# A decoder layer on one core: ScalarE's order in the first batch's maxima, and a third score bank in the second batch

### What does this kernel compute?

```python
def attn(x):                                   # 16 heads of width 8
    h_kk = fexp * h_kk + einsum('bhi,bhj->bhij', bkt, kt)     # scanned over the tokens
    h_kv = fexp * h_kv + einsum('bhi,bhj->bhij', bkt, vt)
    qs = cg_solve(h_kk + diag_lamb, qt, 30)
    ot = einsum('bhi,bhij->bhj', qs, h_kv)
    ...                                        # gate, norm per head, output projection

def xattn(x, ctx):                             # 16 heads, 154 keys
    scores = einsum('bhqd,bhkd->bhqk', q, k) * scale
    O = einsum('bhqk,bhkd->bhqd', softmax(scores), v)
    return O @ Wo + bo

def ffn(x):                                    # 16 experts, top 4 of them per token
    hidden = gelu(einsum('bld,efd->blef', x, w1) + b1)
    exp_out = einsum('blef,edf->bled', hidden, w2) + b2
    return sum(w[..., None] * take_along_axis(exp_out, topi), axis=2)

x = layernorm(x + attn(x)); x = layernorm(x + xattn(x, ctx)); x = layernorm(x + ffn(x))
```

### What does the change do?

In the first batch's maxima ScalarE copies replications 4 and 5 before it makes any of the remaining score keys, and makes those two at a time between the copies of replications 6 to 10. TensorE makes replications 11 and 12 behind the transposes of the maxima, where two warm-up products stood; ScalarE copies them behind its copy of the maxima and ahead of the exponentials. The copy of the score keys' last rows moves behind the exponentials. In the second batch the score pieces from the fifth on go round three banks, the third being the bank of an expert's output, and run three pieces ahead instead of two; the fifth waits for the sum that empties that bank. The first token block of `down_block` is placed ahead of the first two score pieces.

```diff
--- before.py
+++ after.py
@@ -261,7 +261,9 @@
             return 4 * b
 
         def score_bank(b, i):
-            return (6, 7, 0)[i % 3] if b == 0 else 6 + i % 2
+            if b == 0:
+                return (6, 7, 0)[i % 3]
+            return 6 + i % 2 if i < 4 else (y_bank(1), 6, 7)[(i - 4) % 3]
 
 
         IN_PSUM = 5
@@ -570,12 +572,14 @@
 
             def scores(b, i):
                 qd, st = divmod(i, 5)
-                ahead = 3 - b
+                ahead = 3 if b == 0 or i > 4 else 2
                 if i == 0:
                     pe.wait_ge(s["qm_ready"], 2 * b + 1)
                 elif i == 5:
                     pe.wait_ge(s["qm_ready"], 2 * b + 2)
-                if i >= ahead:
+                if b and i == 4:
+                    pe.wait_ge(s["acc_done"], TB * (TAIL["scores"] // FC - NKEPT))
+                elif i >= ahead:
                     pe.wait_ge(s["p_ready"], 20 * b + i - ahead + 1)
                 keys = Kr[:, b, qd, :, :].rearrange("p a n -> p (a n)") if st == 0 else KS[:, b, qd, st - 1, 0:P]
                 inc(mm(PS[:, score_bank(b, i), :], keys, QS[:, qd, :], start=True, stop=True), "sc_ready")
@@ -596,8 +600,11 @@
 
             def cross_step(b, i):
                 qd, st = divmod(i, 5)
-                if i < 17 + b:
-                    scores(b, i + 3 - b)
+                ahead = 3 if b == 0 or i > 2 else 2
+                if i + ahead < 20:
+                    scores(b, i + ahead)
+                if b and i == 2:
+                    scores(b, 5)
                 if st == 0:
                     rest_values(b, qd)
                 elif st == 4:
@@ -799,14 +806,14 @@
             x1_transposes(0)
             cross_queries(0)
             pe.wait_ge(s["ks_ready"], 1)
-            early = {1: ("rep", 6), 3: ("rep", 7), 5: ("rep", 8), 7: ("rep", 9), 9: ("rep", 10), 11: ("rep", 11),
-                     13: ("rep", 12)}
+            early = {1: ("rep", 6), 3: ("rep", 7), 5: ("rep", 8), 7: ("rep", 9), 9: ("rep", 10)}
             for n in range(NQ * TB):
                 score_maxima(0, (n,))
                 if n in early:
                     front(1, early[n])
             maxima_transposes(0)
-            keep_warm(5, 2)
+            front(1, ("rep", 11))
+            front(1, ("rep", 12))
             pe.wait_ge(s["v_ready"], 1)
             pe.wait_ge(s["gate_ready"], 2)
             for i in range(3):
@@ -853,9 +860,9 @@
                     bias_rows(0)
                 u, c = divmod(q + FC, FC)
                 if q == TAIL["scores"]:
+                    down_block(0, u - 1, 0)
                     scores(1, 0)
                     scores(1, 1)
-                    down_block(0, u - 1, 0)
                     for i in range(20):
                         cross_step(1, i)
                         if i in (8, 18):
@@ -1027,11 +1034,11 @@
                     step(A(osq[:, t * P:(t + 1) * P], x2[:, b, t, :], ACT.Square, accum_out=xsq[:, t:t + 1]),
                          "xsq_ready")
 
-            def rep_copies(b):
+            def rep_copies(b, ns):
 
                 act.wait_ge(s["solved"], b)
                 act.wait_ge(s["solved_last"], b)
-                for n in range(KEPT, NR):
+                for n in ns:
                     if n == KEPT + 5:
                         act.wait_ge(s["kvec_ready"], b + 1)
                     act.wait_ge(s["rep_ready"], NR * b + n + 1)
@@ -1108,11 +1115,11 @@
             query_norms(1)
             factors(range(6, DH - 1))
 
-            def score_keys(b, qds):
+            def score_keys(b, qds, heads=range(4)):
 
                 act.wait_ge(s["kxS_ready"], 1)
                 for qd in qds:
-                    for a in range(4):
+                    for a in heads:
                         A(KS[:, b, qd, a, :], f(kxS[:, qd, b * C:(b + 1) * C]), ACT.Copy,
                           scale=hmask[:, qd, a:a + 1]).then_inc(s["act_chain"], 1)
                         count["act_chain"] += 1
@@ -1130,13 +1137,21 @@
             layer_rstd(1)
             x1_columns(0)
             cross_queries(0)
-            score_keys(1, range(2, NQ))
-            rest_keys(1)
+            rep_copies(1, range(KEPT, 6))
+            score_keys(1, (2,), range(2))
+            rep_copies(1, (6,))
+            score_keys(1, (2,), range(2, 4))
+            rep_copies(1, range(7, 9))
+            score_keys(1, (3,), range(2))
+            rep_copies(1, (9,))
+            score_keys(1, (3,), range(2, 4))
+            rep_copies(1, (10,))
             regularised(1)
-            rep_copies(1)
             maxima(0)
+            rep_copies(1, range(11, NR))
             for i in range(20):
                 exps(0, i)
+            rest_keys(1)
             right_sides(1)
             states(1, range(3))
             norm_columns(0)
```

### Where does the old version spend its time?

One profiled execution on the slowest core, in us unless ns is written; L12 is line 12 of the kernel. 1 busy time (PEld: TensorE's weight loads), 2 busy tenths in 40 slices (PEclk: granted clock), 3 DMA queues, 4 the chain that ended last, 5 costly groups with the idle time before them and its releaser, 6 DMA issues.

```text
span 380.5 us, 5350 instructions
## 1 busy us (share of the span) xinstructions
PE 336.9 (89%) x1712; PEld 241.2 (63%) x1712; DVE 301.3 (79%) x558; ACT 234.1 (62%) x416; POOL 171.7 (45%) x184
## 2 busy tenths in 40 slices
PE   8996725786979789999999998899899999999994
PEld 4363212233534559999677897459798888888874
DVE  3799898977899889999778788464586788888865
ACT  3576532657457474564388436674875877877864
POOL 4908877600500014434314189305567896345413
PEclk9999676899999999999999999999999999999999
DMA  6100000000320001131115135103322232443122
GB/s 194 34 2 2 0 0 1 0 0 1 92 76 0 2 0 57 55 111 58 64 49 158 64 115 185 35 2 110 113 83 88 84 89 84 106 112 77 64 55 58
DMA packets 19180, 23.59 MB, mean 62 GB/s; under 512 B 6696, under 2 KB 8640, under 8 KB 19152
## 3 DMA queue, kind: packets, MB, share of 16 engines
q1 hardware_dynamic: 19152, 23.25, 20.1%
HBM read 22.68 MB, written 0.56 MB: 61 GB/s over the span
## 4 chain that ended last, share of the span: by engine, by line
PE 65%; DVE 17%; ACT 9%; issue 4%; POOL 4%; ACTq 0%; DVEq 0%; POOLq 0%
PE PS L720 14%; PE PS L706 7%; PE PS L708 7%; PE PS L707 7%; PE PS L739 3%; PE PS L738 3%; PE PS L740 3%; PE PS L581 2%; DVE PS L1332 2%; PE PS L594 2%; PE PS L548 2%; PE PS L560 2%; POOL tmp L1247 2%; POOL M L1248 2%; PE PS L587 2%
## 5 line engine op out<-in xcount | busy, mean ns | idle before, releaser
L1282 POOL TENSOR_TENSOR w1H<-wrep,onesq 128x512 fp32r<-128x512 f32 x32 | 41.5, 1297 | 165.5 <-PE PS L708 117.1
L1063 ACT ACTIVATE hid<-PS,b_sb 128x512 f32<-128x512 f32 x72 | 48.6, 687 | 46.0 <-PE PS L708 45.6
L720 PEld LDWEIGHTS PS<-wrep,hid 128*128 128x128 f32 x544 | 70.6, 191 | 6.4 <-issue 1.6
L720 PE MATMUL PS<-wrep,hid 128*128 128x128 f32 x544 | 71.7, 275 | 0.4 <-ACT hid L1063 0.4
L706 PE MATMUL PS<-x2H,w1H 128*128 128x512 f32 x126 | 55.2, 438 | 0.2 <-ACT hid L1063 0.2
L708 PE MATMUL PS<-x2H,w1L 128*128 128x512 f32 x126 | 49.5, 393 | 0.0
L707 PE MATMUL PS<-x2L,w1H 128*128 128x512 f32 x126 | 49.4, 392 | 0.0
L1755 DVE TENSOR_TENSOR OsbR<-PS,hidR 128x512 fp32r<-128x512 f32 x56 | 38.7, 691 | 12.8 <-ACT hidR L1077 11.1
L1073 ACT ACTIVATE PS<-PS,b_sb 128x512 f32<-128x512 f32 x56 | 37.1, 662 | 16.9 <-PE PS L708 12.7
L1284 POOL TENSOR_TENSOR w1L<-wrep,w1H 128x512 fp32r<-128x512 f32 x32 | 41.9, 1309 | 2.5
L497 PE MATMUL PS<-xT_sb,wrep 128*128 128x512 f32 x52 | 28.3, 644 | 9.7 <-ACT qinv L910 8.2
(11 more groups left out here) (309 smaller groups left out, 706.0 us busy)
## 6 DMA issues: line engine op xcount, KB each, us to landing
wrep<-in_w1T SPq DMA_DIRECT2D x32, 256.0 KB, 2.8
wrep<-in_w2T SPq DMA_DIRECT2D x18, 256.0 KB, 2.7
gateT<-gate_rows SPq DMA_DIRECT2D x14, 256.0 KB, 3.2
Akk<-in_w2T SPq DMA_DIRECT2D x4, 256.0 KB, 3.8
Akv<-in_w2T SPq DMA_DIRECT2D x4, 256.0 KB, 3.5
M<-in_w2T SPq DMA_DIRECT2D x4, 256.0 KB, 3.5
xT_sb<-in_xT SPq DMA_DIRECT2D x2, 256.0 KB, 2.6
x_sb<-in_xTok SPq DMA_DIRECT2D x1, 512.0 KB
```

The lines of the kernel that those rows point to most:

```text
L720: last = mm(PS[:, y_bank(u), t * P:(t + 1) * P], hid[:, u % 2, c, t * P:(t + 1) * P], w2_sb[:, u % 2, c, :], start=(c == 0), stop=(c == FC ...
L1063: A(hid[:, u % 2, c, :], PS[:, h_bank(b, n), :], ACT.Gelu, bias=b1_sb[:, u % 2, c:c + 1]).then_inc(s["gelu_ready"], 1)
L1282: Gp.tensor_tensor(chunks(w1H), chunks(w1_sb), bc(onesq[:], 1, FC), ALU.mult).then_inc(wh_ready[k], 1)
```

### What were the times without the change?

| | |
|---|---|
| median of the runs before | 382.78 us |
| profiled execution, time | 382.3 us |
| profiled execution, span | 380.5 us |
| TensorE (PE) busy | 336.9 us, 89% |
| VectorE (DVE) busy | 301.3 us, 79% |
| ScalarE (ACT) busy | 234.1 us, 62% |
| GpSimd (POOL) busy | 171.7 us, 45% |
| chain that ended last, by engine | PE 65%, DVE 17%, ACT 9%, issue 4%, POOL 4% |

### Faster or slower?

The edit hardly moved the run time (-0.28%).

Over 11 runs each, the changed kernel takes 381.99 us at the median (380.45 to 383.81) and the kernel before 382.97 us (382.36 to 383.63). The ratio is 0.9972, with a 95% interval of 0.9959 to 0.9984: faster, by about 1.0 us where 4.3 us were forecast.

What follows compares the result with a forecast made beforehand. VectorE's reductions were taken to pace the first batch's maxima, and waits containing an exponential the second batch's scores. From 382.78 us, gains of about 1.5 and 2.8 us gave 378.5 us, range 377.2 to 380.3.

Steps and rivals of the forecast that it cites:

- The maxima: First batch's maxima: VectorE's 1.52 us gap shrinks to an ordinary 0.34 us and one ordinary gap goes, about 1.5 us.
- one gap fewer: First batch's maxima: one ordinary VectorE gap of 0.34 us drops out, counted within the about 1.5 us.
- The two replications moved behind the transposes: After the first batch's maxima: the last two replications cost nothing, replacing two warm-up products that last 1.88 us.
- their copies on ScalarE fit: First batch: ScalarE's two copies of the last replications fit while the maxima go through VectorE.
- The scores: Second batch's scores: three banks take the exponential off the chain, four periods at 0.7 us, 2.8 us in all.
- The term of the first group: Second batch's scores, first of four periods: 0.7 us; filled 0.97 us wait partly returns as first five scores run two ahead.
- What follows the scores: TensorE work behind the second batch's scores: in order and nearly gapless, so it moves up; no size of its own.
- The rival that was named: Two copies, 0.6 us each, precede first exponential and third bank's wait eats both gains: about 384.0 us; slower given 0.03.

### Why the forecast of 378.5 us missed the measured 381.99 us

**The main cause.** In the profiled execution TensorE's granted clock fell to half, 1.2 GHz, in two stretches of about 4 us that the kernel before ran at 2.4 GHz, and about 3.1 of the 3.84 us that the change won were lost there: 1.50 us between the copy of the first batch's maxima and the first exponential (5.03 us against 3.53), and 1.59 us between the two sets of bias rows behind the second batch's x2 rows (11.26 us against 9.67). With two unused products put into the last of the first batch's maxima and one into the wait for the second batch's x2 rows, the clock stayed at full speed from 80 us to the last products and the kernel took 378.96 us, inside the range that was forecast, although it did more work (the kernel before took 383.17 us on that chip).

**The maxima.** The forecast said that VectorE's long gap of 1.52 us, which waited for a copy on ScalarE, would shrink to an ordinary one and give 1.5 us. It shrank to 0.27 us, and the maxima gave 1.61 us. With the last two replications put back into the maxima they gave 1.19 us, so ScalarE's new order is worth that, where 1.18 us were reckoned, and the two replications' absence the other 0.42 us, for which one gap fewer of 0.34 us was reckoned. Right.

**The two replications moved behind the transposes.** The forecast said that they cost nothing, as they take the place of two warm-up products of the same shape, 1.88 us. This step failed. It counted what they do in the new place and not what their absence does in the old one, and it took the granted clock as given. Without them TensorE was busy 2.90 us of the 4 us before the maxima's end, where it had been 3.84, and the clock fell at 105 us, so that they took 3.41 us. Of eight kernels traced, the three whose last maxima had nothing in TensorE's gaps show this fall (4.80 to 5.03 us to the first exponential) and the five with something in the gaps, be it the replications or unused products, do not (3.53 us each). With the two put back alone the kernel took 379.74 us; with the gaps filled by unused products and the two left behind the transposes it took 380.07 us, and the pair 1.88 us. Their place in front of the first score piece costs nothing at full clock, and their copies on ScalarE fit, as the forecast had it. The Trainium skill, TensorE: Matmul & The Clock Gate, "Part 1: The HAM clock gate", says that the throttled clock is the default and that activity releases it, by how busy the engine was recently. Ahead of this fall the busy times agree, 2.90 us against 3.84 of 4; but a thin stretch alone does not decide it: with the new scores and the old maxima TensorE was busy 3.32 of 5 us from 91 to 96 us, and the clock stayed at full speed.

**The scores.** The forecast took 0.7 us from each of four groups, 2.8 us. Measured are 0.24, 0.76, 0.76 and 0.47, 2.23 us in all. The mechanism was right: no exponential is on the chain there any longer. The term of the first group was too large, since its fifth piece now waits for the VectorE sum that empties the third bank, up to 238.48 us, which VectorE starts only at 237.35, behind its cast of the query rows. So was that of the last: before, an expert block ran beneath its two exponentials, and this block, 0.89 us, is now on the chain in their place.

**What follows the scores.** The forecast said that the work behind the scores is in order and nearly gapless and so moves up as a whole. It moved up by 2.0 us, to the first bias rows at 273.83 us instead of 275.85, and then lost 1.59 us to the second fall. This step failed too. The fall near 275 us is in the traces of four of the six kernels with the new scores and in neither of the two with the old ones. The two without it are the one with unused products in both places and the one with them in the maxima only, whose profiled execution had a fall of some 11 us at 136 us instead. What sets it off is not settled. The wait for the x2 rows ahead of it leaves TensorE as idle in the kernel before (3.93 of 5 us busy) and there is no fall; an unused product in that wait alone did not remove it (11.25 us); and in the changed kernel TensorE was busy 5.00 of 5 us between the wait and the fall. Nor is it shown that the product in this wait was needed where the fall was gone: with those in the maxima alone, four of ten runs took 378.66 to 379.11 us. The Trainium skill, TensorE: Matmul & The Clock Gate, "Part 1: The HAM clock gate", says that the watch on the engine's activity runs free and is not reset when a kernel starts, so that the point at which the clock changes varies. That would fit falls which come and go when the program shifts by a microsecond or two, but no run here shows this watch itself. Whether a fixed program shifted by a known time gains or loses this fall was not tried.

**The range and the other side.** The range, 377.2 to 380.3 us, holds the mechanisms of the change and no change of the clock. The rival that was named was that the two copies on ScalarE end up in front of the first exponential and that the wait for the third bank eats the rest. The second part came true only as the smaller first group. The first did occur, but with the half clock: the second copy ran from 109.02 to 109.61 us, right ahead of the exponential at 109.64, as its replication was late; with the clock at full speed ScalarE sat idle 0.22 us between the two.

### What carries over to other kernels?

Work that is moved off a stretch where TensorE only just keeps busy leaves a gap there, and the bill can come in the stretch behind it at half clock: here two replications, moved to where they cost nothing by their durations, cost 1.5 us. When a reordering wins less than its waits say, look at the granted clock by stretch, before and after, ahead of any search for new waits. Fillers can test it: if added products bring the clock back and make the kernel faster, as here, the clock was the cause.

### What did the runs show of the hardware that was not expected?

The clock's falls are not bound to a kernel alone. The changed kernel with two unused products in its maxima took from 378.66 to 383.70 us in ten runs, and its profiled execution, at 383.70 us, stood at half clock from within 136 to within 147 us, behind the first batch's x2 rows; the kernel with the two replications put back had a fall there of some 3 us and took from 379.05 to 383.85 us. The mean granted clock of single runs goes with the time: of the ten, the four fastest, 378.66 to 379.11 us, have 0.973 to 0.977, the three slowest, 382.71 to 383.70 us, 0.960 to 0.962. With a further product in the wait for the second batch's x2 rows four runs lay within 0.11 us, 378.89 to 379.00. So stretches at half clock are, in some kernels, also a source of spread from run to run. They are not the only one: with the new scores alone two runs with the same mean clock, 0.966, took 380.03 and 382.26 us.

Nor did the falls need a long idle time of TensorE: in the changed kernel the longest gap in the 10 us ahead of the fall at 105 us was 1.13 us, in the 10 us ahead of that at 275 us 1.02 us.
